# The ternary layer's output: scaled by ScalarE and added by GpSimd in place of one VectorE operation

## The edit

The operation of `add_out` is split. ScalarE now scales the PSUM bank by f2 into a new SBUF buffer (two of them, in turn), and raises `out_scaled`, which lets TensorE reuse the bank. GpSimd then adds that buffer to the residual. ScalarE does its part at the ADD pairs behind its cast, and GpSimd behind the taps of the same pair; GpSimd's loop runs two steps longer for that. VectorE does neither.

```diff
@@ -1479,6 +1479,7 @@
         am = sb("am", [P, SUB, MP])
         a2, un, ru = sb("a2", [P, SUB]), sb("unit", [P, SUB]), sb("ru", [P, SUB])
         mg = sb("mean_gate", [P, 1])
+        os_ = [sb(f"out{i}", [P, D]) for i in range(2)]
         f2 = [sb(f"f2_{i}", [P, SUB]) for i in range(2)]
 
         pb = lambda n, s, d=F32: ctx.enter_context(nc.psum_tensor("E_" + n, s, d))
@@ -1497,7 +1498,8 @@
         tl, ce, co, t0, t2, sil = (sem(n) for n in ("tap_left", "centre_even", "centre_odd", "taps_added", "tap_right", "silu"))
         y_tr, amk, a2_ok, un_ok, ru_ok, f_ok = (sem(n) for n in (
             "y_turned", "amax_pair", "token_max", "unit_ok", "ru_ok", "f_ok"))
-        sp_mm, q8, qb, o_mm, o_ok = sem("ru_spread"), sem("y_int8"), sem("y_bf16"), sem("out_made"), sem("out_added")
+        sp_mm, q8, qb, o_mm, o_ev, o_ok = (sem(n) for n in (
+            "ru_spread", "y_int8", "y_bf16", "out_made", "out_scaled", "out_added"))
 
         QUANT, CAST, OUT, ADD = (4, 5, 6, 7), (5, 6, 7, 0), (7, 1, 3, 5), (6, 0, 2, 4)
         r_dr, out_dr = tile_view(io["x3_d"]), tile_view(io["out"])
@@ -1596,7 +1598,7 @@
             def project_out(n, c):
 
                 pe.wait_ge(qb, SUB * n + c + 1)
-                need(pe, o_ok, SUB * n + c)
+                need(pe, o_ev, SUB * n + c)
                 for k in range(MC):
                     mm = pe.matmul(OP[:, :], yb[:, k, c * P:(c + 1) * P], w2q[:, k, :], start=k == 0, stop=k == MC - 1)
                 mm.then_inc(o_mm, 1)
@@ -1656,24 +1658,36 @@
                 pool.tensor_tensor(hs[i % NBUF][:, :, 0:TILE + 2:TILE + 1], hh[:, 2 * p:2 * p + 2, t:2 * STEPS:STEPS],
                                    cst["ones"][:, 0:4].rearrange("p (a t) -> p a t", a=2), ALU.mult).then_inc(h_halo, 1)
 
+            def add_out(n, c):
+
+                if c == 0:
+                    pool.wait_ge(r_in[n % 2], 16 * (n // 2 + 1))
+                pool.wait_ge(o_ev, SUB * n + c + 1)
+                pool.tensor_tensor(R[n % 2][:, c, :], R[n % 2][:, c, :], os_[c % 2][:, :], ALU.add).then_inc(o_ok, 1)
+
             pool.wait_ge(cw_ok, 1)
             pool.wait_ge(conv_in, 32)
             pool.wait_ge(hh_ok, 1)
             halo(0, 0)
-            for n in range(STEPS):
+            for n in range(STEPS + 2):
                 for p in range(MP):
                     i = MP * n + p
-                    pool.wait_ge(h_s, i + 1)
-                    need(pool, t0, i - 1)
-                    pool.tensor_scalar(U[i % 2][:, 0, :], hs[i % NBUF][:, 0, 1:TILE + 1], cw[:, 2 * p, 1:2],
-                                       cb[:, 2 * p:2 * p + 1], ALU.mult, ALU.add).then_inc(ce, 1)
-                    if i + 1 < MP * STEPS:
-                        halo((i + 1) // MP, (i + 1) % MP)
-                    pool.wait_ge(tl, 2 * (i + 1))
-                    pool.wait_ge(co, i + 1)
-                    pool.wait_ge(ce, i + 1)
-                    y = Y[n % 2][:, 2 * p:2 * p + 2, :]
-                    pool.tensor_tensor(y, y, U[i % 2][:, :, :], ALU.add).then_inc(t0, 1)
+                    if n < STEPS:
+                        pool.wait_ge(h_s, i + 1)
+                        need(pool, t0, i - 1)
+                        pool.tensor_scalar(U[i % 2][:, 0, :], hs[i % NBUF][:, 0, 1:TILE + 1], cw[:, 2 * p, 1:2],
+                                           cb[:, 2 * p:2 * p + 1], ALU.mult, ALU.add).then_inc(ce, 1)
+                        if i + 1 < MP * STEPS:
+                            halo((i + 1) // MP, (i + 1) % MP)
+                        pool.wait_ge(tl, 2 * (i + 1))
+                        pool.wait_ge(co, i + 1)
+                        pool.wait_ge(ce, i + 1)
+                        y = Y[n % 2][:, 2 * p:2 * p + 2, :]
+                        pool.tensor_tensor(y, y, U[i % 2][:, :, :], ALU.add).then_inc(t0, 1)
+                    if p in ADD:
+                        done = n - 1 if p == ADD[0] else n - 2
+                        if 0 <= done < STEPS:
+                            add_out(done, ADD.index(p))
 
         @block.scalar
         def _(act):
@@ -1705,8 +1719,16 @@
 
             def unit_out(n):
                 act.wait_ge(un_ok, n + 1)
-                need(act, o_ok, SUB * (n - 1))
                 act.activation(f2[n % 2][:, :], un[:, :], ACT.Copy, scale=mg[:, :]).then_inc(f_ok, 1)
+
+            def scale_out(n, c):
+
+                k = SUB * n + c
+                act.wait_ge(o_mm, k + 1)
+                need(act, o_ok, k - 1)
+                if c == 0:
+                    act.wait_ge(f_ok, n + 1)
+                act.activation(os_[c % 2][:, :], OP[:, :], ACT.Copy, scale=f2[n % 2][:, c:c + 1]).then_inc(o_ev, 1)
 
             def silu(i):
                 act.wait_ge(t2, 2 * i + 2)
@@ -1735,6 +1757,10 @@
                         s = n - 1 if p else n - 2
                         if 0 <= s < STEPS:
                             to_bf16(s, CAST.index(p))
+                    if p in ADD:
+                        s = n - 1 if p == ADD[0] else n - 2
+                        if 0 <= s < STEPS:
+                            scale_out(s, ADD.index(p))
 
         @block.vector
         def _(dve):
@@ -1784,13 +1810,6 @@
                 dve.tensor_tensor(y8[:, :, toks], Y[n % 2][:, :, toks],
                                   SBK[:, toks].rearrange("p (a t) -> p a t", a=1).to_broadcast([P, MC, P]),
                                   ALU.mult).then_inc(q8, 1)
-
-            def add_out(n, c):
-                dve.wait_ge(o_mm, SUB * n + c + 1)
-                dve.wait_ge(r_in[n % 2], 16 * (n // 2 + 1))
-                dve.wait_ge(f_ok, n + 1)
-                dve.scalar_tensor_tensor(out=R[n % 2][:, c, :], in0=OP[:, :], scalar=f2[n % 2][:, c:c + 1],
-                                         in1=R[n % 2][:, c, :], op0=ALU.mult, op1=ALU.add).then_inc(o_ok, 1)
 
             dve.wait_ge(conv_in, 32)
             dve.tensor_scalar(cw[:, :, :], cw[:, :, :], mean[:, 0:1], None, ALU.mult).then_inc(cw_ok, 1)
@@ -1814,10 +1833,6 @@
                             units(n - 1)
                         if p in QUANT:
                             quantise(n - 1, QUANT.index(p))
-                    if p in ADD:
-                        done = n - 1 if p == ADD[0] else n - 2
-                        if 0 <= done < STEPS:
-                            add_out(done, ADD.index(p))
 
 
 _OUT_SHAPE = (NB, S, D)
```

## The computation

```python
def act_quant(x):
    scale = 127.0 / jnp.clip(jnp.max(jnp.abs(x), axis=-1, keepdims=True), 1e-05)
    return jnp.clip(jnp.round(x * scale), -128, 127) / scale
def weight_quant(w):
    scale = 1.0 / jnp.clip(jnp.mean(jnp.abs(w)), 1e-05)
    return jnp.clip(jnp.round(w * scale), -1, 1) / scale
def bit_linear(x, w):
    ...
    return jnp.einsum('bsd,hd->bsh', xq, wq)
...
h = bit_linear(x, w1)                 # 512 -> 2048
h = depthwise_conv1d(h.transpose(0, 2, 1), conv_w, conv_b)   # three taps along the sequence
h = h.transpose(0, 2, 1)
h = jax.nn.silu(h)
return bit_linear(h, w2)              # 2048 -> 512
...
x = x + jnp.tanh(g_xattn[0]) * _L0_xattn_ref(_layernorm(x, axis=-1), ...)
x = x + jnp.tanh(g_ffn[0]) * _L0_ffn_ref(_layernorm(x, axis=-1), ...)
x = x + jnp.tanh(g_xattn[1]) * _L1_xattn_ref(_layernorm(x, axis=-1), ...)
x = x + jnp.tanh(g_ffn[1]) * _L1_ffn_ref(_layernorm(x, axis=-1), ...)
```

## The kernel as it stood

| | |
|---|---|
| time, median of 3 runs | 2031.3 us (2029.82 to 2041.83) |
| profiled execution's own time | 2034.14 us |
| its span | 2032.4 us |
| VectorE busy, whole span | 1249.5 us (61%) |
| TensorE busy, whole span | 1643.6 us (81%) |
| in 1800 to 1850 us: PE, DVE, ACT, POOL busy of 50 us | 41.17, 47.97, 37.53, 38.00 us |
| mean granted TensorE clock, share of full speed | 0.92 |

### Profiler output for the unedited kernel

The page is one execution under the profiler, slowest core; times in us unless marked ns, Lnnn a source line. Parts: engine busy times, 40 slices in busy tenths (PEclk is TensorE's granted clock), DMA queues, the critical chain, the costliest instruction groups (busy, mean ns, idle before and its releaser), DMA issues. The chain is left out here.

```text
span 2032.4 us, 23886 instructions
## 1 busy us (share of the span) xinstructions
PE 1643.6 (81%) x8804; PEld 876.0 (43%) x8804; DVE 1249.5 (61%) x1984; ACT 817.9 (40%) x1253; POOL 542.0 (27%) x472
## 2 busy tenths in 40 slices
PE   5788889884426788966999999999998557888887
PEld 3444444431203563425555555545443233444443
DVE  3577887785681343413546556556555449999996
ACT  3444444430561452304333233233222047777774
POOL 3122222220011210012121111111101048777771
PEclk9899998998667999987999999999999879999999
DMA  4012222112800243522011020110100140111121
GB/s 161 18 42 84 83 83 83 63 63 83 321 17 25 73 131 100 161 88 106 4 43 52 21 73 16 59 54 20 52 32 21 62 167 21 58 58 58 63 77 43
DMA packets 77666, 144.23 MB, mean 71 GB/s; under 512 B 12529, under 2 KB 21925, under 8 KB 77050
## 3 DMA queue, kind: packets, MB, share of 16 engines
q1 hardware_dynamic: 76602, 139.68, 20.0%
q0 software_dynamic: 960, 3.15, 0.5%
HBM read 99.78 MB, written 43.03 MB: 70 GB/s over the span
## 5 line engine op out<-in xcount | busy, mean ns | idle before, releaser
L561 PE MATMUL D_TX<-D_wo,D_oT 128*128 128x512 f32 x384 | 170.3, 597 | 2.5 <-DVE D_res L701 1.6
L515 ACT ACTIVATE D_probs<-D_SC 128x512 f32<-128x512 f32 x128 | 66.1, 603 | 223.1 <-PE D_SC L623 223.1
L1676 POOL TENSOR_TENSOR E_y<-E_y,E_centre 128x1024 f32<-128x1024 f32 x64 | 151.6, 2368 | 12.1 <-ACT E_y L1703 10.1
L1601 PE MATMUL E_OP<-E_w2q,E_yb 128*128 128x512 bf16 x512 | 130.5, 414 | 26.0 <-ACT E_yb L1688 21.8
L1592 PE MATMUL E_HP<-E_xT,E_w1q 128*128 128x512 bf16 x512 | 124.3, 387 | 9.0 <-DMA E_w1q<-w1b_d 6.1
L785 DVE TENSOR_TENSOR D_oT<-D_OB,D_rz 128x512 f32<-128x512 f32 x64 | 44.0, 688 | 133.3 <-PE D_OB L590 132.9
L1668 POOL TENSOR_SCALAR E_centre<-E_hs,E_cw,E_cb 128x512 f32<-128x512 f32 x64 | 107.8, 1684 | 63.9 <-DVE E_hs L1748 63.6
L552 PE MATMUL D_PJ<-D_xT_high,D_wq_high 128*128 128x512 f32 x236 | 101.9, 432 | 20.2 <-POOL D_xT_low L414 7.9
L419 POOL TENSOR_TENSOR D_rstd<-D_var,minus_half 128x1 f32<-128x1 f32 x32 | 17.4, 545 | 377.1 <-DVE D_var L707 377.1
L561 PEld LDWEIGHTS D_TX<-D_wo,D_oT 128*128 128x128 f32 x384 | 71.4, 191 | 85.3 <-issue 82.0
L1757 DVE SCALAR_TENSOR_TENSOR E_y<-E_hs,E_cw,E_y 128x512 f32<-128x512 f32 x128 | 107.2, 877 | 0.0
(11 more groups left out here) (332 smaller groups left out, 3739.8 us busy)
## 6 DMA issues: line engine op xcount, KB each, us to landing
A_x<-in_x SPq DMA_DIRECT2D x8, 1024.0 KB, 5.3
A_res<-in_x SPq DMA_DIRECT2D x8, 1024.0 KB, 5.8
x_d<-A_res SPq DMA_DIRECT2D x8, 1024.0 KB, 4.3
xn_d<-A_xn SPq DMA_DIRECT2D x8, 1024.0 KB, 8.3
W_raw<-in_w1T SPq DMA_DIRECT2D x16, 512.0 KB, 4.2
W_raw<-in_w2T SPq DMA_DIRECT2D x16, 512.0 KB, 4.2
D_x<-x_d SPq DMA_DIRECT2D x8, 1024.0 KB, 5.6
D_res<-x_d SPq DMA_DIRECT2D x8, 1024.0 KB, 5.7
```

The lines of the kernel that those rows point to most:

```text
L515: act.activation(pr[:, g, :], SC[:, g, :], ACT.Exp, scale=scale).then_inc(s_ex, 1)
L561: mm = pe.matmul(out_banks[c], oT[par][:, k, c * P:(c + 1) * P], wo[:, k, :], start=k == 0, stop=k == QT - 1)
L1601: mm = pe.matmul(OP[:, :], yb[:, k, c * P:(c + 1) * P], w2q[:, k, :], start=k == 0, stop=k == MC - 1)
L1676: pool.tensor_tensor(y, y, U[i % 2][:, :, :], ALU.add).then_inc(t0, 1)
```

## On the chip

The kernel now needs 0.69% more time.

The kernel with the change took 2051.44 us (median of 18 runs) where the kernel before took 2036.37 us beside it: a ratio of 1.0069, 95% interval 1.0052 to 1.0086, so 14 us slower by the ratio.

A forecast was written before the change was run, and what follows sets the result against it. VectorE, busy for nearly all of a step, was taken as bound by its handover with TensorE and by GpSimd blocking its taps. 2031.3 us plus 8 for six steps and 2 at the end gave 2041, forecast as 2040, range 2026 to 2058.

The forecast's parts named there:

- Taking the additions off VectorE: Last layer, each step: removing four 0.75 us additions from VectorE gains 0.66 us, not 3 us; only chunk 3 saves its time.
- about 2 us of blocking a step: Last layer's tap operations: GpSimd's new additions slide later GpSimd additions into VectorE's tap pairs, about 2 us more per step.
- net, 1.3 us a step: Each of six full steps: about 2 us more blocking less 0.66 us gained, some 1.3 us longer, 8 us in all.
- The whole blocking: VectorE's taps in the last layer: the about 2 us more per step was attributed to GpSimd's additions.
- The end: End of the last layer: ScalarE's cast waits for the previous step's last chunk, last addition crosses two engines; about 2 us more.
- the new additions fall beside operations that read PSUM: Strongest way of not being slower: additions beside VectorE's PSUM operations are undisturbed, 0.66 us per step outweighs the end; 2029 us.
- the additions start late, behind ScalarE's cast: Chunk 1's addition, about 1.2 us, waits for ScalarE's scaling behind its cast, then stands ahead of the next tap pairs.

## Review

### Why the prediction came out near, and which terms were off

The forecast was 2040 us against 2031.3 before, some 9 us slower; measured were 14 us by the ratio of 1.0069, and 11.1 us in the layer that was changed. The main cause of the slowdown is that GpSimd's additions, 1.27 us each, stand at pairs where they meet VectorE's taps or push GpSimd's own tap additions into them. Without the additions the layer's main stretch, from the first to the last scaling out of the projection bank on VectorE, fell from 348.2 us to 337.2, below the 339.9 of the kernel before; with the same additions at four other pairs it was 337.3 us.

The clock that TensorE is granted (1.00 is full speed) differs from step to step: with neither scaling nor addition a step of the same work took 43.90 us at 0.96 and 42.21 at 1.00. At 0.96 a step in the middle took 44.56 to 44.57 us before, 45.46 to 45.75 with the change, 44.23 to 44.34 without the additions, and 44.23 to 44.33 with them at the other pairs.

- **Taking the additions off VectorE was to be worth 0.66 us a step, not 3 us, as TensorE's turn ends when the addition does.** This held: with no engine doing the operation a step at 0.96 went from 44.57 to 43.90 us, 0.67 us. The stretch fell by 8.5 us there, but by an estimate from the output chunks that a lower clock slowed, 4.9 us of that are the clock's, which leaves 3.6 us where about 4 were counted.
- **GpSimd's additions were to add about 2 us of blocking a step.** VectorE's taps took 121.5 us in place of 107.2, 14.3 us, or 2.4 us for each of six steps. As net, 1.3 us a step was forecast. Between the reciprocals that make a step's units, six steps took 1966.19 - 1699.18 = 267.0 us before and 1981.42 - 1705.93 = 275.5 us after, 1.4 us more for each. That it comes so near is partly luck: the sixth of them ran at 0.93 after and at 0.96 before. At 0.96 a step was 0.9 to 1.2 us longer.
- **The whole blocking was put down to the additions; this was the step that failed.** ScalarE's scaling, which was counted at nothing there, lengthens the taps too: with it alone they took 114.0 us, 6.8 us over before, about half of the 14.3. It stands ahead of the next pair's taps on ScalarE, and GpSimd's tap additions waited 16.1 us in all for those, against 12.7 in a kernel with neither operation. Against that kernel, at 0.96, the scaling with TensorE's wait for the bank made a step 0.3 to 0.4 us longer, and the additions at their pairs another 1.1 to 1.5 us. So the sum came out near because the two together, 1.6 to 1.9 us a step, are close to the 2 us that were put down to the additions alone.
- **The end was to cost about 2 us.** It was 2.8 us. ScalarE's order shows it in the timeline after: the first cast of the last step stands behind the scaling of the chunk before, though its quantising ended at about 2022.2 us.

```profile
2020.01 8.88 DVE L1810 TENSOR_TENSOR E_y<-E_y,E_SB 128x2048 int8<-128x2048 f32 x4 [0.74 <-PE E_SB L1621]
2023.47 0.69 ACT L1731 ACTIVATE E_out<-E_OP,E_f 128x512 f32<-128x512 f32 x1 [6.24 <-PE E_OP L1603]
...
2024.24 3.70 ACT L1702 ACTIVATE E_yb<-E_y 128x2048 bf16<-128x2048 int8 x2
```

- **That the new additions fall beside operations that read PSUM, and so cost nothing, was the way for the time not to rise.** At four other pairs this came true (337.3 us). At the pairs of the change it did not, but those that did fall beside such operations were harmless, as this timeline of the kernel after shows:

```profile
1805.53 1.28 POOL L1666 TENSOR_TENSOR E_res<-E_res,E_out 128x512 f32<-128x512 f32 x1
1805.64 1.21 DVE L1774 TENSOR_TENSOR E_hs<-E_HP,E_rs 128x1024 f32<-128x1024 f32 x1
```

The scaling out of PSUM took its usual 1.21 us beside the addition, where the taps, with two operands in SBUF, took 1.95 to 2.47 us in place of 1.41. The Trainium skill, page "SBUF — State Buffer", section "Who interferes with whom", says that a VectorE instruction with two SBUF inputs contends with a GpSimd instruction that reads SBUF, that the second to issue is blocked until the first ends, and that a VectorE instruction with at most one SBUF input, outside the two-port modes, does not contend. By these rows the trace agrees.

That the additions start late, behind ScalarE's cast, does not show as a cost: at 0.96 one step took 45.59 us with VectorE scaling early in ScalarE's place, and two took 45.50 us with chunk 1 alone scaled ahead of the cast, against 45.46 to 45.75 in the change. What stays open is the whole. The two took 1.0023 and 1.0034 of before, less than the change's 1.0069, but the mean granted clock of their runs was 0.919 and 0.916 and of the change's 0.914, and these runs do not tell how much of the difference that makes, nor what set the clock. Nor is it shown where the 3 us lie by which the measured 14 us exceed the layer's 11.1.

### What to carry to other kernels

Before work is taken off the busiest engine, ask what it waits for right behind that work: here four operations of 0.75 us were worth 0.67 us a step, since the next one waited for another engine anyway. Work that goes to GpSimd is not only to be fitted into its idle time, but between the VectorE operations that take two operands from SBUF: the same 32 additions cost 1.1 to 1.5 us a step (11.0 us of the stretch) at one set of pairs and about nothing at another. A short operation at the end of a busy run on a third engine delays what that engine hands out next: one of 0.67 us on ScalarE, four times a step, cost 0.3 to 0.4 us a step together with the wait that TensorE has for it. And steps of two profiles are to be compared at the same granted clock: VectorE scaling early looked 3.3 us better than the change over the stretch (344.9 against 348.2 us), and was no better in the one step at the change's clock.

### What the runs showed of the hardware that was not expected

The same 16 matmuls of an output chunk took 3.6 us in one place and 6.5 in another, by the clock that was granted. In the timelines the two runs waited alike ahead of the same chunk, near the end of the layer. The kernel after, and then the run with the additions at other pairs:

```profile
2012.88 3.61 PE L1603 MATMUL E_OP<-E_w2q,E_yb 128*128 128x512 bf16 x16 [1.24 <-ACT E_out L1731]
```

```profile
1993.52 6.50 PE L1608 MATMUL E_OP<-E_w2q,E_yb 128*128 128x512 bf16 x16 [1.26 <-ACT E_out L1736]
```

Busy time by stretch of these two kernels (columns: PE, PEld, DVE, ACT and POOL busy us with their instructions, granted clock, DMA share, GB/s):

```profile
2012.00:2017.00 5.00, 4.12 (x23) 2.29 (x24) 0.91 (x1) 2.15 (x4) 1.27 (x1) 1.00 0.00 0
```

```profile
1993.00:2000.00 7.00, 6.48 (x18) 2.43 (x19) 0.52 (x1) 1.32 (x2) 1.26 (x1) 0.54 0.00 0
```

The granted clock was 1.00 in one, the upper of the two levels (2.4 GHz), and 0.54 in the other, close to the lower (1.2 GHz). TensorE had waited 1.24 and 1.26 us before. This one chunk is 2.9 us of the 4.2 us by which the end of the layer (behind VectorE's last scaling out of the projection bank) is longer with the moved additions than with the change. The same happens inside one profile: in the kernel with neither scaling nor addition the 16 matmuls took 5.31 us in one step and 3.63 in the next, and TensorE had waited 3.11 us for ScalarE's cast ahead of both. What decides it is not shown. It is why single steps differ by 1 or 2 us, and why the conclusions above go by steps at the same granted clock.
